# Image stretch with folded gamma and beta and roots off GpSimd, and expert results added into one row per token

**Profile.** One profiled execution on the slowest core, in us unless ns is written; L12 is line 12 of the kernel. 1 busy time (PEld: TensorE's weight loads), 2 busy tenths in 40 slices (PEclk: granted clock), 3 DMA queues, 4 the chain that ended last, 5 costly groups with the idle time before them and its releaser, 6 DMA issues.

```text
span 1035.9 us, 17784 instructions
## 1 busy us (share of the span) xinstructions
PE 808.3 (78%) x4507; PEld 722.3 (70%) x4507; DVE 673.9 (65%) x1960; ACT 530.9 (51%) x1113; POOL 633.5 (61%) x598
## 2 busy tenths in 40 slices
PE   3578787777777775522899999999999999995443
PEld 3356665655556654422899999999999999994332
DVE  3567666675767674421677777777787777774454
ACT  2354444443434442201677777777777777773000
POOL 1215878888788888773467676766766666676000
PEclk9667777787878886555999999999999999998555
DMA  5223232323233322131123344324342522242997
GB/s 177 99 81 126 83 121 86 124 92 117 82 123 100 110 98 76 64 117 61 55 79 120 106 123 132 109 80 148 100 145 78 190 80 85 82 159 70 331 328 280
DMA packets 67656, 124.75 MB, mean 120 GB/s; under 512 B 12825, under 2 KB 45634, under 8 KB 67618
## 3 DMA queue, kind: packets, MB, share of 16 engines
q1 hardware_dynamic: 44194, 77.22, 23.8%
q0 software_dynamic: 17088, 35.55, 10.0%
q10 hardware_dynamic: 6336, 11.54, 3.0%
HBM read 65.48 MB, written 58.79 MB: 120 GB/s over the span
## 4 chain that ended last, share of the span: by engine, by line
PE 46%; POOL 27%; issue 10%; DMA 8%; DVE 5%; ACT 2%; SPq 1%; POOLq 1%; DVEq 0%; ACTq 0%
POOL rows L1063 21%; PE pR L383 6%; DMA z<-outs 6%; PE pM L388 6%; PE pM L389 6%; PE pM L390 6%; POOL rstd L1048 4%; PE pT L388 3%; PE pT L390 3%; PE pT L389 3%; PE pX L390 3%; PE pX L388 3%; PE pX L389 3%; POOL rnorm L1053 1%; DMA xg<-rows 1%
## 5 line engine op out<-in xcount | busy, mean ns | idle before, releaser
L1084 POOL DMA_INDIRECT outs<-y_tm,orow x276 | 304.7, 1104 | 169.4 <-DVE y_tm L986 105.2
L1063 POOL DMA_INDIRECT rows<-f_tm,slot x256 | 255.0, 996 | 78.5 <-issue 76.0
L958 DVE TENSOR_TENSOR hl<-t_cm,hh 128x768 fp32r<-128x768 f32 x184 | 176.6, 960 | 48.7 <-ACT hh L689 45.3
L388 PE MATMUL pM<-hh,weights 128*128 128x384 f32 x368 | 128.2, 348 | 0.0
L389 PE MATMUL pM<-hl,weights 128*128 128x384 f32 x368 | 124.2, 338 | 0.0
L390 PE MATMUL pM<-hh,weights 128*128 128x384 f32 x368 | 124.2, 337 | 0.0
L679 ACT ACTIVATE t_cm<-pT,cols 128x384 f32<-128x384 f32 x184 | 97.0, 578 | 43.1 <-PE pT L390 35.4
L383 PE MATMUL pX<-ident,f_tm 128*128 128x128 f32 x192 | 42.7, 396 | 77.2 <-ACT f_tm L577 62.3
L1048 POOL TENSOR_TENSOR rstd<-var,mhalf 128x8 f32<-128x8 f32 x32 | 54.3, 1697 | 70.4 <-DVE var L753 69.8
L679 ACT ACTIVATE t_cm<-pX,cols 128x384 f32<-128x384 f32 x184 | 96.7, 572 | 0.0
L689 ACT ACTIVATE hh<-t_cm 128x768 fp32r<-128x768 f32 x92 | 77.9, 847 | 29.6 <-PE pM L390 24.4
(11 more groups left out here) (151 smaller groups left out, 1839.4 us busy)
## 6 DMA issues: line engine op xcount, KB each, us to landing
xg<-rows SPq DMA_DIRECT2D x92, 198.0 KB
images<-in_x SPq DMA_DIRECT2D x32, 512.0 KB, 4.7
z<-outs SPq DMA_DIRECT2D x16, 1024.0 KB, 7.0
x2d<-images SPq DMA_DIRECT2D x16, 512.0 KB, 4.7
images<-x2d SPq DMA_DIRECT2D x16, 512.0 KB, 6.9
out<-images ACTq DMA_DIRECT2D x16, 512.0 KB, 6.2
rows<-z SPq DMA_DIRECT2D x16, 396.0 KB, 3.2
outs<-y_tm,orow POOLq DMA_INDIRECT x276
```

The lines of the kernel that those rows point to most:

```text
L388: pe.matmul(dst, ah, bh, start=start, stop=False)
L958: ve.tensor_tensor(hl[half][:, :], h[half][:, 0:HALF * TILE], hh[half][:, :].bitcast(F32), ALU.subtract)\
L1063: po.indirect_dma_start(rows[:, :], bass.IndirectOffsetOnAxis(ap=slot[par][:, k, s:s + 1], axis=0), f_tm[par][:, s, :], None).then_inc(row ...
L1084: po.indirect_dma_start(outs[:, :], bass.IndirectOffsetOnAxis(ap=orow[j][:, s:s + 1], axis=0), y_tm[j][:, s, :], None).then_inc(outs_sent[ ...
```

**Timings so far.**

| | before |
|---|---|
| time, median of 3 runs | 1039.14 us (1036.53 to 1040.33) |
| profiled execution | 1037.61 us, span 1035.9 us |
| PE busy | 808.3 us, 78% |
| DVE busy | 673.9 us, 65% |
| ACT busy | 530.9 us, 51% |
| POOL busy | 633.5 us, 61% |
| bytes moved by DMA | 124.75 MB, mean 120 GB/s |

**Task.**

```python
# image: t = tokens x channels (1024 x 128); _ln_c has eps 1e-6, _ln_t has 1e-5
t = layernorm(_ln_c(x), 1e-5) * ln_gamma + ln_beta
q, k, v = split(t @ W_qkv)                      # 8 heads of 32
q = q / max(|q|, 1e-12) * exp(temperature)      # norms over the 1024 tokens
k = k / max(|k|, 1e-12)
attn = softmax(einsum('bhin,bhjn->bhij', q, k) * 8.0)     # 32 x 32 per head
x = x + (attn applied to v) @ W_out + b_out
# experts, per token
xf = _ln_t(to_tokens(x))
top_w, top_i = top_k(xf @ Wg + bg, 2);  top_w = softmax(top_w)
out = sum over the 2 of  top_w * (gelu(xf @ W1[e] + b1[e]) @ W2[e] + b2[e])
result = x + out
```

**Patch.** In the image stage gamma and beta are multiplied into the weights once (`fold`), so the two VectorE passes over each image go; the normalised values get 1 added (`nb1_piece`), and `fold` carries beta through the sum over the channels. The reciprocal roots become a logarithm and an exponential on ScalarE and one Newton step on VectorE. The turn of x2 also multiplies with the centred gate weights, so the gate's logits come out of the same product, and the second turn, the copy and the product for the logits go. The scores are scaled by k's norms and masked by TensorE instead of VectorE, and the ranks inside an image are summed on VectorE. The table of places is new. In the later stages `outs` has one row per token, which is zeroed by 16 transfers in the image stage; the sends of the experts add into it, and GpSimd waits at the end of each expert until that expert's sends have landed. The last stage loads one row per token, in 4 buffers instead of 2 and in a layout of 4 KB per partition, and adds nothing before the turn. The diff is cut to its core.

```diff
-        LOGITS, RANKS = slice(0, SUBS * E), slice(SUBS * E, SUBS * E + (SUBS + 1) * E)
+        x2_places = [(pX2, 0, 3), (pX2, BANK, 3)]
+        x2_banks = [x2_places + [(pR[par], 0, 2)] for par in range(2)]
+        x2_tm = [[bank[:, at + i * SPAN:at + (i + 1) * SPAN] for bank, at, n in x2_banks[par] for i in range(n)] for par in range(2)]
+        BEFORE, TOTAL = slice(2 * SPAN, 2 * SPAN + E), slice(2 * SPAN + E, 2 * SPAN + 2 * E)
...
+            def zero_outs(first, count):
+
+                for n in range(count):
+                    sp.dma_start(outs_v[first + n], zeros[:, :]).then_inc(S["zeroed"], 16)
+
+            sp.wait_ge(S["zeros_ready"], 1)
+            zero_outs(0, 2)
+            sp.dma_start(outs[ALL:ALL + PAIR, :].rearrange("(p s) c -> p (s c)", p=P), zeros[:, 0:PAIR]).then_inc(S["zeroed"], 16)
+
             def x2_of_turn(r):
+                zero_outs(r * 2, 2)
                 for par in range(2):
...
-            outs_v = outs[0:TOP * ALL, :].rearrange("(n s p k) c -> n p s (k c)", s=SUBS, p=P, k=TOP)
-
-            def load_z(n, par):
-                sp.dma_start(z[par][:, :, :, :].rearrange("p s k c -> p s (k c)"), outs_v[n]).then_inc(z_loaded[par], 16)
+            def load_z(n, b):
+                sp.dma_start(z[b][:, :], outs_v[n]).then_inc(z_loaded[b], 16)
 
             for e in range(E):
                 sp.wait_ge(filled[e], 16 * LEAST)
             for j in range(2):
                 sp.wait_ge(outs_sent[j], all_pairs * (16 * SUBT) + 16)
             for n in range(IMAGES):
-                sp.wait_ge(S["z_added"], n + 1)
-                load_z(n, n % 2)
+                if n >= Z_BUFFERS:
+                    sp.wait_ge(S["z_turned"], n - Z_BUFFERS + 3)
+                load_z(n, n % Z_BUFFERS)
             for par in range(2):
                 sp.wait_ge(result_stored[par], 16 * IMAGES // 2)
 
...
-            def rk_mm(n, par):
-
-                pe.wait_ge(S["qk_ready"], (n + 1) * (1 + GROUPS))
-                pe.matmul(pM[par][:, INNER:2 * INNER], ones[:, :], flat(diagk[par]), start=True, stop=True)\
-                  .then_inc(S["rk_done"], 1)
+            def scm_mm(n, par):
+
+                pe.wait_ge(S["qk_ready"], (n + 1) * 2)
+                pe.wait_ge(S["sct_ready"], n + 1)
+                if early(n):
+                    pe.wait_ge(S["copied"], COPIES)
+                pe.matmul(pM[par][:, 0:INNER].rearrange("p (g j) -> p g j", j=P), identR[:, :], over_subs(maskR[:, :], GROUPS),
+                          start=True, stop=False)
+                for g in range(GROUPS):
+                    mm = pe.matmul(pM[par][:, sub_of(g)], scT[par][:, g, :], diagk[par][:, g, :], start=False, stop=g == GROUPS - 1)
+                mm.then_inc(S["scm_done"], 1)
...
             def x2_turn(n, par):
+
                 pe.wait_ge(S["x2_ready"], n + 1)
-                turn_all(pX2, lambda s: x_res[par][:, sub_of(s)], SUBS, S["x2_turned"])
-
-            def xf_turn(n, par):
-                pe.wait_ge(S["xf_ready"], (n + 1) * SUBS)
-                turn_all(pX2, lambda s: f_tm[par][:, s, 0:C], SUBS, S["xf_turned"])
-
-            def logits_mm(n, par):
-                pe.wait_ge(S["xfc_ready"], n + 1)
-                if not early(n):
+                if early(n):
+                    pe.wait_ge(S["ident_copied"], 1)
+                else:
                     pe.wait_ge(S["rows_ready"], n - 1)
                 for s in range(SUBS):
-                    mm = pe.matmul(pR[par][:, s * E:(s + 1) * E], xfc[par][:, sub_of(s)], wg[:, :], start=True, stop=True)
-                mm.then_inc(S["logits_done"], 1)
+                    mm = pe.matmul(x2_tm[par][s], x_res[par][:, sub_of(s)], ident_wg[:, :], start=True, stop=True)
+                mm.then_inc(S["x2_turned"], 1)
...
-            def result_turn(n, par):
+            def result_turn(n, b):
                 pe.wait_ge(S["result_ready"], n + 1)
-                pe.wait_ge(S["z_added"], n + 3)
-                turn_all(pZ[par], lambda s: zsum[par][:, s, :], SUBS, S["z_turned"])
+                pe.wait_ge(z_loaded[b], (n - b) * (16 // Z_BUFFERS) + 16)
...
+            def rsqrt_seed(seed, var, shift, var_ready, log_done, seed_ready):
+
+                def piece(n, par):
+                    act.wait_ge(S[var_ready], n + 1)
+                    act.activation(seed[par][:, :], var[par][:, :], ACT.Ln, bias=shift).then_inc(S[log_done], 1)
+                    act.wait_ge(S[log_done], n + 1)
+                    act.activation(seed[par][:, :], seed[par][:, :], ACT.Exp, scale=-0.5).then_inc(S[seed_ready], 1)
+                return piece
+
+            def rnorm_seed(n, par):
+
+                act.wait_ge(S["ss_ready"], n + 1)
+                act.activation(rseed[par][:, :], ss[par][:, :], ACT.Ln, scale=SS_SCALE).then_inc(S["rlog_done"], 1)
+                act.wait_ge(S["rlog_done"], n + 1)
+                act.activation(rseed[par][:, :], rseed[par][:, :], ACT.Exp, scale=-0.5, bias=log_root[:, :])\
+                  .then_inc(S["rseed_ready"], 1)
...
             def xf_half(half):
                 def piece(n, par):
-                    act.wait_ge(S["nb2_ready"], n + 1)
+                    act.wait_ge(S["lg_ready"], (n + 1) * len(x2_banks[par]))
                     if not early(n):
                         act.wait_ge(rows_sent[par][half], (n - par) * (8 * HALF_SENDS))
-                    normalise(pX2, f_tm[par], rstd2[par], nb2[par], range(half * HALF_SUBS, (half + 1) * HALF_SUBS), "xf_ready")
+                    normalise([t[:, 0:C] for t in x2_tm[par]], f_tm[par], rstd2[par], nb2[par], range(half * HALF_SUBS, (half + 1) * HALF_SUBS), "xf_ready")
                 return piece
-
-            def xfc_out(n, par):
-                act.wait_ge(S["xf_turned"], n + 1)
-                act.activation(xfc[par][:, :], pX2[:, :], ACT.Copy).then_inc(S["xfc_ready"], 1)
...
-            def minus_mean(mom, rstd, nb, rstd_ready, done):
+            def newton(mom, var, shift, seed, square, refined, rstd, nb, names):
+
+                seed_ready, steps, nb_ready = names
 
                 def piece(n, par):
-                    ve.wait_ge(S[rstd_ready], n + 1)
-                    ve.scalar_tensor_tensor(nb[par][:, :], mom[par][:, 0, :], -0.5, rstd[par][:, :], ALU.mult, ALU.mult)\
-                      .then_inc(S[done], 1)
+                    s0, sq, rf = seed[par][:, :], square[par][:, :], refined[par][:, :]
+                    ve.wait_ge(S[seed_ready], n + 1)
+                    ve.tensor_tensor(sq, s0, s0, ALU.mult).then_inc(S[steps], 1)
+                    ve.wait_ge(S[steps], n * NEWTON_STEPS + 1)
+                    ve.scalar_tensor_tensor(sq, var[par][:, :], shift, sq, ALU.add, ALU.mult).then_inc(S[steps], 1)
+                    ve.wait_ge(S[steps], n * NEWTON_STEPS + 2)
+                    ve.scalar_tensor_tensor(rf, sq, -3.0, s0, ALU.add, ALU.mult).then_inc(S[nb_ready], 1)
+                    ve.wait_ge(S[nb_ready], n * 3 + 1)
+                    ve.tensor_scalar(rstd[par][:, :], rf, -0.5, None, ALU.mult).then_inc(S[nb_ready], 1)
+                    ve.scalar_tensor_tensor(nb[par][:, :], mom[par][:, 0, :], 0.25, rf, ALU.mult, ALU.mult)\
+                      .then_inc(S[nb_ready], 1)
                 return piece
 
-
-
-            ln1 = moments(pT, "x_turned", stats1, mom1, var1, ("stats1_done", "mom1_done", "var1_ready"),
-                          1.0 + LN_EPS, LN_EPS * LN_C_EPS)
-            ln2 = moments(pX2, "x2_turned", stats2, mom2, var2, ("stats2_done", "mom2_done", "var2_ready"), 1.0, LN_EPS)
-
-
-            def affine(n, par):
-
-                ve.wait_ge(S["xhat_ready"], (n + 1) * SUBS)
-                ve.tensor_tensor(t_tm[par], t_tm[par], over_subs(gammaB[:, :], SUBS), ALU.mult).then_inc(S["scaled_t"], 1)
-                ve.wait_ge(S["scaled_t"], n + 1)
-                ve.tensor_tensor(t_tm[par], t_tm[par], over_subs(betaB[:, :], SUBS), ALU.add).then_inc(S["t_ready"], 1)
+            ln1 = moments([[pT[:, sub_of(s)] for s in range(SUBS)]] * 2, "x_turned", stats1, mom1, var1, ("stats1_done", "mom1_done", "var1_ready"), 1.0 + LN_EPS)
+            ln2 = moments([[t[:, 0:C] for t in x2_tm[par]] for par in range(2)], "x2_turned", stats2, mom2, var2, ("stats2_done", "mom2_done", "var2_ready"), 1.0)
+            nb2_piece = newton(mom2, var2, LN_EPS, seed2, square2, refined2, rstd2, nb2,
+                               ("seed2_ready", "newton2", "nb2_ready"))
+
+            def nb1_piece(n, par):
+
+                s0, sq, m2r, nb = seed1[par][:, :], square1[par][:, :], rstd1[par][:, :], nb1[par][:, :]
+                ve.wait_ge(S["seed1_ready"], n + 1)
+                ve.tensor_tensor(sq, s0, s0, ALU.mult).then_inc(S["newton1"], 1)
+                ve.wait_ge(S["newton1"], n * NEWTON_STEPS + 1)
+                ve.scalar_tensor_tensor(sq, var1[par][:, :], LN_EPS * LN_C_EPS, sq, ALU.add, ALU.mult).then_inc(S["newton1"], 1)
+                ve.wait_ge(S["newton1"], n * NEWTON_STEPS + 2)
```

(138 more changed lines are left out.)

188 lines of the change are left out of this document (103 added, 85 removed).

**Predicted.** It took GpSimd and a dependent chain to bound the image stage, TensorE the expert stage, DMA and then TensorE's turns the last: 1039 - 48 - 7 - 20 + 8 = 972 us, range 935 to 1008.

**After the run.** Change in run time: +0.37%.

The changed kernel takes 1042.69 us (median of 20 runs, 1040.52 to 1045.25) where the kernel before takes 1039.31 us beside it (1034.77 to 1043.17). The ratio is 1.0037, with a 95% interval from 1.0025 to 1.005. The profiled execution took 1043.22 us, with a span of 1041.5 us.

A forecast was written before the change was run, and what follows sets the result against it.

The forecast's parts named there:

- 8 us more: Expert stage: adding sends also read and so land later, and GpSimd waits at each expert's end; 8 us more.
- the other case: Expert stage: adding sends cost GpSimd over 1.7 us, 13 us a turn, about 1100 us in all; slower had chance 0.05.
- 43 to 45 us a pair of images: Image stage: forecast time per image pair, above GpSimd's floor of 41.5 us, where a pair took 50 us before.
- the chain of dependent steps through one accumulator: Image stage: products, adding, turning, statistics, normalising and root steps through pX2 take near 18 of an image's 21 us.
- 48 us less: Image stage: forecast gain over the image pairs, 8 x 6 us.
- 7 us less at the fill and the drain: Image stage, its fill and drain: the chain is shorter there, giving 7 us less.
- the floor before it added the chain: Image stage: with the roots off GpSimd, its sends alone need 41.5 us a pair.
- 20 us less: Last stage: moving 16.8 MB instead of 25.2 saves 27 us at 307 GB/s, but TensorE's turns limit the gain to 20.
- TensorE's turns: Last stage: at half clock, 8 x 0.428 = 3.4 us an image, 55 us for 16, claimed to set the pace.

**Why the prediction was wrong.**

**The main cause.** GpSimd, which issues the expert results, needs 1541 ns (median) for a send that adds where it needs 959 ns for a plain one, and takes 0.30 us from one send to the next. By the mean of 1.64 us, six sends with their steps need 11.7 us, more than the 9.8 us of a turn in the kernel before, in which TensorE was the limit. The expert stage, from its first to its last send, went from 450.0 to 564.6 us, and GpSimd's sends and steps alone take 535 us of it. With plain sends in place of adding ones, and nothing else changed, the whole kernel took 933.09 us instead of 1042.69, with an expert stage of 455.0 us. With plain sends and a fill of 639 ns on GpSimd ahead of each, it took 1011.66 us, with a stage of 533.0 us: GpSimd's time alone brings back 78.0 of the 109.6 us that adding costs (564.6 - 455.0), though a send with its fill (1.87 us with the steps) is still shorter than an adding send (1.94 us). Leaving out every sixth adding send brought the kernel to 971.35 us.

**The step that failed: "8 us more" for the expert stage.** The prediction gave adding only a later landing and a wait at each expert's end, and left GpSimd's time for a send at 1.10 us. It did name the other case, that sends cost over 1.7 us, pace the stage at 13 us a turn and make the kernel take about 1100 us, but gave a slower kernel a chance of 0.05 and an equal one 0.02. What was measured is this mechanism at a smaller size: 1.64 us on average from 1.10, and 564.6 / 46 = 12.3 us a turn. The price didn't have to reach 1.7 us, and the trace of the kernel before showed how little room there was. Six sends of 1.10 us with 0.3 us between are 8.4 us, and a turn took 9.8 us. The room was 1.4 / 6 = 0.23 us a send, and the price of adding, which no row of the trace before could show, was 0.54 us. A price that is unknown and has to stay below 21% of a send deserved a chance far above 0.05.

**The landing and the wait.** These were the two things in the prediction's 8 us. With adding sends into two rows per token and no wait at the experts' ends the stage took 546.4 us: the wait and the shared rows are 18.2 us together, more than twice the 8 us by themselves. In that kernel GpSimd's sends and steps take 541 us and it waits only 7 us for results, so a later landing can have cost no more than that there. Adding sends do land later. Where VectorE waited for a landing, it was released 3.8 us (median of 70 times, least 3.25) after the start of the last send that it waited for, and 2.5 us (median of 41, least 2.26) with plain sends and fills; 0.6 us of the difference is GpSimd's longer time for the send itself. The stage of the fill kernel is 31.6 us shorter than that of the changed kernel, but this doesn't measure the landing: its GpSimd had 19 us less to do. What is left open is the kernel with every sixth adding send left out. Its stage of 491.3 us is 36 us above that with plain sends, though GpSimd needs only 449 us by itself; it waits 44 us for results. How much of this is the later landing and how much the wait at the experts' ends with no slack on either engine, no run separates.

The Trainium skill, page "DMA: Bandwidth & Descriptors", section "Rules for kernel authors", says of an accumulating DMA that it reads its destination and writes it later and that nothing holds the bytes in between, so the earlier DMA's semaphore has to be waited for. By that the wait at the experts' ends belongs to one row per token and cannot just be dropped; no run here left it out where two sends meet in a row.

**The image stage was forecast too small.** The prediction counted 43 to 45 us a pair of images because of the chain of dependent steps through one accumulator, which makes 48 us less, and 7 us less at the fill and the drain: 55 us. It was 73.4 us, and the new image stretch alone brought the kernel from 1039.24 to 966.89 us. From the first to the last image send there are 328.2 us where there were 389.3, so 41.0 us a pair instead of 48.7. This is the floor that 32 sends set (32 x (0.97 + 0.30) = 40.6 us), close to the 41.5 us that the prediction named as the floor before it added the chain. The chain was not the limit. This line of the changed kernel, from its waits between 150 and 350 us, shows that GpSimd never stood still there but for the step between its sends:

```profile
POOL rows L1136 <- issue: 47.6, 156, 0.3
```

The first image send came 12.3 us earlier.

**The last stage was forecast too small as well**, 20 us less where it was 35.2. The step that failed is that TensorE's turns, 128 of 0.428 us or 55 us in all, would set the pace. Durations of products that overlap can't be added up: in the kernel before, 64 turns with a mean of 428 ns kept TensorE busy for 15.8 us, not for 64 x 0.428 = 27.4 us, so all 128 need about 32 us, even at half clock. In the changed kernel they kept it busy for 26.3 us, and it waited 22.5 us for loads. The transfers set the pace, and these were sized wrongly too: they reached 386 GB/s at a share of 0.97, against 307 GB/s at 0.88 before. Whether the four buffers or the new layout did this was not separated. TensorE's granted clock averaged 0.67 instead of 0.50, between the levels of 1.2 and 2.4 GHz, in a stretch in which it was busy 25.5 of 41 us and not 21.9 of 56. These are the groups of turns in the last stage of the changed kernel, 350 to 399 ns a turn where it was 428:

```profile
L407 PE MATMUL pT<-ident,z 128*128 128x128 f32 x64 | 14.3, 399 | 22.8 <-DMA z<-outs 19.3 <-DVE images L1119 3.5
L407 PE MATMUL pX<-ident,z 128*128 128x128 f32 x64 | 12.0, 350 | 4.7 <-DMA z<-outs 3.2 <-DVE images L1119 1.5
```

The two undersized gains (18.4 and 15.2 us) are a third of the miss in the expert stage (106.6 us), and have the other sign.

**What to carry to other kernels.**

When a change makes an instruction of a less busy engine do more, work out first how much dearer it may become: here an engine at 8.4 of 9.8 us a turn had 0.23 us a send to give. If the new form's price stands in no trace, measure it alone before building on it, and give the case that it is dear a chance to match. A long wait for a transfer to land can be the issuing engine's backlog; a dummy on that engine, with the old transfer, tells the two apart. Add up what the engine then needs by itself before reading a small difference as the transfer's: here the dummy fell short by 0.07 us a send, which is 19 us over the stage. And don't multiply the mean duration of instructions that overlap by their number; their busy time is what the engine needs.

**What the runs showed of the hardware.**

An adding indirect send of 128 rows of 512 bytes takes GpSimd 1541 ns against 959 ns, and the least values, 1533 and 952 ns, are as far apart, so it isn't contention. Its packets are also more. The first line below is GpSimd's queue in the kernel before from 600 to 800 us (123 sends), the second that of the changed kernel from 480 to 800 us (156 sends).

```profile
q0 software_dynamic: 3956, 8.10, 11.5%
```

```profile
q0 software_dynamic: 22463, 10.23, 35.6%
```

A plain send makes 3956 / 123 = 32 packets and an adding send 22463 / 156 = 144, more than one for each of its 128 rows, and the queue's share of the DMA engines' time is 35.6% instead of 11.5% at about the same number of bytes a send. The Trainium skill, page "DMA: Bandwidth & Descriptors", section "SWDGE vs HWDGE vs iDMA", says that GpSimd computes each descriptor in software and that a packet can hold up to 64 of them. Several descriptors in a packet fits the plain sends' 32 packets for 128 rows; the adding sends' 144 packets show no such grouping. Which step makes each adding send dearer for GpSimd the profile doesn't show.
